# Two product homes in a transformer block's first projection, and waits moved to first use

## The diff under test

- In the L0 projection `q_ps` has two homes of 128 x 1024; the query products alternate between them, and ScalarE's copy into `qs` is gone: the squares and the scaling read PSUM. Products of a tile wait for the scaling two tiles back.
- The null products are a step of their own behind the transposes, and their scores read PSUM.
- ScalarE empties both banks of the turned queries; the copy of two heads into the first-queries tile goes to GpSimd, out of `O`.
- The bias tables are kept in the tile `O`; the stage no longer waits for their store. The waits stand ahead of the first load of the bias and of the first write to `O`.
- In the L2 projection the pairs alternate between the two halves of `q_ps`; key transposes come behind pair 1. The staging tiles live on into the attention, and the wait for the pairs' placing stands at each first use there.
- A square root at the end of the tables' stage and of the experts has the roots' table of functions loaded there.
- Dummy matmuls of `keep_warm` are 256 columns wide in the projection, and more of them.

```diff
@@ bias_tables
-    table = [sb(f"table{l}", [H, TABLE]) for l in range(NL)]
+    homes = keep["O"][0:H, :, :, :].rearrange("p a t n -> p (a t n)")
+    table = [homes[:, at(l, TABLE)] for l in range(NL)]
...
             sp.wait_ge(x_in, 16)
-            for l in range(NL):
-                sp.wait_ge(stored[l], 16)
...
             silu(3)
+            a.activation(std[0][:, 0:1], eps[:, :], ACT.Sqrt)
@@ project
-    q_ps = ps("q_ps", [P, H * DH])
+    q_ps = ps("q_ps", [P, 2, H * DH])
-    warm_ps = ps("warm_ps", [P, ONE_BANK])
+    warm = x_ps[:, 0, KD * P:2 * KD * P]
...
+        def queries_of(t):
+            return q_ps[:, (t + 1) % 2, :]
+        def null_of(t):
+            return x_ps[:, 1, 0:H]
...
-        pair_ps = [q_ps[:, :], tr_ps[:, 0:2, :].rearrange("p a n -> p (a n)")]
+        pair_ps = [q_ps[:, 1, :], q_ps[:, 0, :]]
@@ project, sync
                 sp.wait_ge(second_in, 16 * 2)
-                for n in range(2):
-                    sp.wait_ge(placed[n], 64 * (PAIRS // 2))
@@ project, gpsimd
+            if cosine:
+                pool.wait_ge(ones_made, 1)
+                for t in range(NQ):
+                    pool.wait_ge(emptied[0], 1 + t + 1)
+                    pool.tensor_copy(q2[0:DH, :, at(t, P)], QH[0:DH, 0, t, :].rearrange("p (a n) -> p a n", n=P))
@@ project, vector
-                pipelined(v, NQ, [(low_halves, 0), (norms, 1), (scale, 1), (empty, 0), (null_scores, 1), (values, 1)])
+                pipelined(v, NQ, [(norms, 1), (low_halves, 0), (scale, 1), (null_scores, 1), (values, 1)])
@@ project, scalar
-                wait(a, qn_ready, t - 1)
-                wait(a, null_done, t - 1)
-                a.activation(null_raw[:, t % 2, :], x_ps[:, 1, 0:H], ACT.Copy)
-                a.activation(qs[:, t % 2, :, :], q_ps[:, :].rearrange("p (h n) -> p h n", h=H), ACT.Copy).then_inc(q_taken, 1)
...
-                a.activation(sq[:, :, :], qs[:, t % 2, :, :], ACT.Square).then_inc(sq_ready, 1)
+                a.activation(sq[:, :, :], queries_of(t).rearrange("p (h n) -> p h n", h=H), ACT.Square).then_inc(sq_ready, 1)
...
-                heads = tr16[:, 0, :].rearrange("p (a n) -> p a n", n=P)
-                a.activation(q2[0:DH, :, at(t, P)], heads[0:DH, 0:2, :], ACT.Copy)
+                if t == 0:
+                    for sem_of_table in keep["stored"]:
+                        a.wait_ge(sem_of_table, 16)
                 a.activation(QH[:, 0:HALF // 2, t, :], tr16[:, 0, :].rearrange("p (a n) -> p a n", n=2 * P), ACT.Copy).then_inc(emptied[0], 1)
+                a.wait_ge(turned[1], 1 + t + 1)
+                a.activation(QH[:, HALF // 2:H // 2, t, :], tr16[:, 1, :].rearrange("p (a n) -> p a n", n=2 * P), ACT.Copy).then_inc(emptied[1], 1)
...
-                pipelined(a, NQ, [(high_halves, 0), (squares, 1), (roots, 1), (take_next_q, 2), (empty, 0)])
+                pipelined(a, NQ, [(roots, 1), (next_squares, 2), (high_halves, 1), (empty, 0)])
@@ project, tensor
-                wait(pe, q_taken, t)
-                if t == 0:
+                wait(pe, qn_ready, t - 1)
+                if t == 1:
                     pe.wait_ge(kv_taken, 1)
...
-                pipelined(pe, NQ, [(products, 2), (keys_first, 2), (values, 1), (turn_q, 0)])
-                keep_warm(pe, keep["zeros16"], warm_ps[:, :], 8)
+                pipelined(pe, NQ, [(products, 2), (keys_first, 2), (values, 1), (turn_q, 0), (null_products, 1)])
+                keep_warm(pe, keep["zeros16"], warm, 16)
             else:
-                pair_products(0)
-                turn_keys()
-                for j in range(1, PAIRS):
+                for j in range(PAIRS):
                     pair_products(j)
                     if j == 1:
+                        turn_keys()
                         turn_value()
@@ attend, sync and tensor
+                if not cosine:
+                    sp.wait_ge(keep["placed"][u // 2 % 2], 64 * (u // 4 + 1))
...
+                    if not cosine:
+                        pe.wait_ge(keep["placed"][u // 2 % 2], 64 * (u // 4 + 1))
@@ experts, scalar
+            a.activation(next_root[:, :], z[:, 0:1], ACT.Sqrt)
@@ program, sync's first loads
+                if L == "L0":
+                    for l in range(2):
+                        sp.wait_ge(stored[l], 16)
```

More of the change, by code:

```diff
@@ L125, in keep_warm @@
     for _ in range(n):
-        pe.matmul(out, zeros[:, 0:P], zeros[:, :], start=True, stop=True)
+        pe.matmul(out, zeros[:, 0:P], zeros[:, 0:out.shape[1]], start=True, stop=True)
 def pipelined(eng, tiles, plan):
@@ L605, in bias_tables, with project @@
     sc.close()
-def project(nc, keep, tag, cosine, prepared, first_q, load_first, load_second):
+def project(nc, keep, tag, cosine, prepared, first_q, load_first, load_second, staging=None):
     tiles = NQ = NT
@@ L660, in project @@
     if cosine:
-        qs = sb("qs", [P, 2, H, DH])
         sq = sb("sq", [P, H, DH])
@@ L667, in project @@
         ns = sb("ns", [P, H])
-        null_raw = sb("null_raw", [P, 2, H])
         xT_k = sb("xT_k", [P, KD, NT * P])
         QR = xT_k[:, :, :].bitcast(F16).rearrange("p a (h n) -> p a h n", n=P)
-        q_product, q_taken, sq_ready, ss_ready, nrm_ready, qn_ready, q_hi, q_lo, null_sum, chain = (
-            sem(n) for n in ("q_product", "q_taken", "sq_ready", "ss_ready", "nrm_ready", "qn_ready", "q_hi", "q_lo",
+        q_product, null_made, sq_ready, ss_ready, nrm_ready, qn_ready, q_hi, q_lo, null_sum, chain = (
+            sem(n) for n in ("q_product", "null_made", "sq_ready", "ss_ready", "nrm_ready", "qn_ready", "q_hi", "q_lo",
                              "null_sum", "chain"))
+        def queries_of(t):
+            return q_ps[:, (t + 1) % 2, :]
+        def null_of(t):
+            return x_ps[:, 1, 0:H]
     else:
@@ L676, in project @@
         xT_k = xT
-        pair_hi, pair_lo = ([sb(f"pair_{half}{n}", [P, S], F16) for n in range(2)] for half in ("hi", "lo"))
-        pair_ps = [q_ps[:, :], tr_ps[:, 0:2, :].rearrange("p a n -> p (a n)")]
+        pair_hi, pair_lo = staging
+        pair_ps = [q_ps[:, 1, :], q_ps[:, 0, :]]
         pair_product, pair_split, pair_lo_ready, second_in = (
             sem(n) for n in ("pair_product", "pair_split", "pair_lo_ready", "second_in"))
-        placed = [sem("placed0"), sem("placed1")]
+        placed = keep["placed"]
     HALF = H // 2
@@ L801, in scale @@
                 wait(v, q_hi, t - 1)
-                v.tensor_tensor(qn[:, t % 2, :, :], qs[:, t % 2, :, :], spread(rn[:, :], DH), ALU.mult).then_inc(qn_ready, 1)
+                v.tensor_tensor(qn[:, t % 2, :, :], queries_of(t).rearrange("p (h n) -> p h n", h=H), spread(rn[:, :], DH), ALU.mult).then_inc(qn_ready, 1)
             def low_halves(t):
@@ L808, in low_halves @@
                                        in1=QR[:, t % 2, :, 0:DH], op0=ALU.mult, op1=ALU.subtract).then_inc(q_lo, 1)
-            def empty(t):
-                v.wait_ge(turned[1], 1 + t + 1)
-                v.tensor_copy(QH[:, HALF // 2:H // 2, t, :], tr16[:, 1, :].rearrange("p (a n) -> p a n", n=2 * P)).then_inc(emptied[1], 1)
             def null_scores(t):
-                v.wait_ge(q_taken, t + 1)
-                v.tensor_tensor(ns[:, :], null_raw[:, t % 2, :], rn[:, :], ALU.mult).then_inc(null_sum, 1)
+                v.wait_ge(null_made, t + 1)
+                v.tensor_tensor(ns[:, :], null_of(t), rn[:, :], ALU.mult).then_inc(null_sum, 1)
                 v.wait_ge(null_sum, t + 1)
@@ L870, in _ @@
             a.wait_ge(kv_product, 1)
-            kv = q_ps[:, :].rearrange("p (t n) -> p t n", t=NT)
+            kv = q_ps[:, 0, :].rearrange("p (t n) -> p t n", t=NT)
             a.activation(k_raw[:, :, :], kv[:, :, 0:DH], ACT.Copy)
@@ L886, in place_keys, with squares @@
                 a.activation(K1[:, :], tr16[:, 0, :], ACT.Copy).then_inc(emptied[0], 1)
-            def take_q(t):
+            def squares(t):
                 a.wait_ge(q_product, t + 1)
-                wait(a, qn_ready, t - 1)
-                wait(a, null_done, t - 1)
-                a.activation(null_raw[:, t % 2, :], x_ps[:, 1, 0:H], ACT.Copy)
-                a.activation(qs[:, t % 2, :, :], q_ps[:, :].rearrange("p (h n) -> p h n", h=H), ACT.Copy).then_inc(q_taken, 1)
-            def squares(t):
-                a.wait_ge(q_taken, t + 1)
                 wait(a, ss_ready, t)
-                a.activation(sq[:, :, :], qs[:, t % 2, :, :], ACT.Square).then_inc(sq_ready, 1)
+                a.activation(sq[:, :, :], queries_of(t).rearrange("p (h n) -> p h n", h=H), ACT.Square).then_inc(sq_ready, 1)
             def roots(t):
@@ L929, in pair_high, with next_squares @@
                 a.activation(pair_hi[j % 2][:, :], pair_ps[j % 2], ACT.Copy, scale=Q_SCALE).then_inc(pair_split, 1)
-            def take_next_q(t):
+            def next_squares(t):
                 if t > 0:
-                    take_q(t)
+                    squares(t)
             if cosine:
-                take_q(0)
+                squares(0)
```

(31 more changed lines are left out.)

## What the kernel has to compute

```python
def attention_layer(x, ...):             # L0 and L3; L2 is alike, without l2norm, with a given bias
    xn = ln(x, g_norm)                   # x: 512 x 256 for each batch row
    q = (xn @ Wq).reshape(b, n, 16, 64)  # 16 heads of 64
    k, v = split(xn @ Wkv)               # one head of keys and values, shared by all
    q = l2norm(q) * q_scale
    k = l2norm(k) * k_scale
    sim = einsum('bhid,bjd->bhij', q, k) * 8.0 + rel_pos_bias(n, w0, b0, g0, w1, b1, g1, w2, b2)
    attn = softmax(where(causal, neg, sim))
    return ln(merge_heads(attn @ v) @ Wout, g_out)
x = x + L0(x)      # cosine attention
x = x + L1(x)      # mixture of 8 experts, 2 shared
x = x + L2(x)      # plain attention
x = x + L3(x)      # cosine attention
```

## Where the time went without the edit

| what | before |
| --- | --- |
| median of 3 runs | 852.48 us |
| the three runs | 850.03, 852.48, 867.0 us |
| the profiled execution's own time | 848.15 us |
| its span (slowest core) | 846.4 us |
| PE, DVE, ACT, POOL busy | 90%, 80%, 68%, 49% of the span |
| L0 projection, first instruction to first score of the attention | 61.21 to 131.07 us |
| L2 projection, the same | 443.62 to 493.96 us |

### Its profile

How to read it: one execution, slowest core, us unless ns; L and a number is a source line. 1 busy time by engine, 2 the same in 40 slices (tenths; PEclk the granted TensorE clock), 3 DMA queues, 4 the chain that set the end, 5 groups by cost and what they waited for, 6 DMA issues and landing times. The chain is left out here.

```text
span 846.4 us, 21875 instructions; the slowest of 8 cores (833.3 to 846.4 us)
## 1 busy us (share of the span) xinstructions
PE 758.5 (90%) x7955; PEld 579.6 (68%) x7955; DVE 674.0 (80%) x1498; ACT 577.3 (68%) x1270; POOL 416.5 (49%) x726
## 2 busy tenths in 40 slices
PE   5878887999999979899988979999999988787996
PEld 2425545878888879578875458788888787455775
DVE  7755887999999958477864459999999867566994
ACT  2336677999999955225444259999999832547993
POOL 1900003668888723785660035788887545002651
PEclk9889999999999999999998979999999999879999
DMA  5011003978656400200004849999999320115540
GB/s 139 0 24 35 1 1 60 199 174 193 129 115 119 89 14 2 62 1 1 2 1 136 219 134 249 280 260 246 276 244 249 68 61 23 28 24 153 133 122 14
DMA packets 106475, 90.52 MB, mean 107 GB/s; under 512 B 69444, under 2 KB 88160, under 8 KB 106368
## 3 DMA queue, kind: packets, MB, share of 16 engines
q1 hardware_dynamic: 105328, 88.08, 44.9%
q10 hardware_dynamic: 1040, 1.05, 0.5%
HBM read 67.51 MB, written 0.43 MB: 80 GB/s over the span
## 5 line engine op out<-in xcount | busy, mean ns | idle before, releaser
L1640 DVE CUSTOM_DVE_ANT_0 L2a_prob<-L2a_s_ps,L_bias,NS 128x896 f32<-128x896 f32 (+6 forms) x112 | 88.3, 820 | 2.1 <-PE L2a_s_ps L1554 1.4
L1566 PE MATMUL L2a_t_ps<-ident,L2a_prob 128*128 128x128 f32 x512 | 86.0, 281 | 1.8 <-ACT L2a_prob L1681 1.7
L1681 ACT ACTIVATE L2a_prob<-L2a_prob,L2a_ext 128x896 f32<-128x896 f32 (+6 forms) x112 | 86.3, 774 | 0.4 <-DVE L2a_ext L1640 0.4
L1649 DVE SCALAR_TENSOR_TENSOR L2a_pT_lo<-L2a_t_ps,L2a_pT_hi 128x512 f16<-128x512 f32 x128 | 82.8, 678 | 2.5 <-ACT L2a_pT_hi L1689 2.4
L1681 ACT ACTIVATE L0a_prob<-L0a_prob,L0a_ext 128x128 f32<-128x128 f32 (+6 forms) x112 | 80.1, 726 | 0.0
L1640 DVE CUSTOM_DVE_ANT_0 L0a_prob<-L0a_s_ps,L_bias,NS 128x128 f32<-128x128 f32 (+6 forms) x112 | 78.9, 739 | 1.2 <-PE L0a_s_ps L1554 0.7
L1566 PE MATMUL L0a_t_ps<-ident,L0a_prob 128*128 128x128 f32 x448 | 75.4, 280 | 0.8 <-ACT L0a_prob L1681 0.8
L1649 DVE SCALAR_TENSOR_TENSOR L0a_pT_lo<-L0a_t_ps,L0a_pT_hi 128x512 f16<-128x512 f32 x112 | 71.5, 683 | 4.0 <-ACT L0a_pT_hi L1689 4.0
L1689 ACT ACTIVATE L2a_pT_hi<-L2a_t_ps 128x512 f16<-128x512 f32 x128 | 70.6, 588 | 2.3 <-PE L2a_t_ps L1566 0.7
L1552 PE MATMUL L2a_s_ps<-K,O 128*128 128x512 f16 (+1 forms) x192 | 61.4, 333 | 5.2 <-PEq L106 4.1
L1552 PE MATMUL L0a_s_ps<-K,O 128*128 128x512 f16 (+2 forms) x192 | 58.4, 326 | 4.4 <-DVE L0a_ext L1640 3.4
(11 more groups left out here) (542 smaller groups left out, 2708.4 us busy)
## 6 DMA issues: line engine op xcount, KB each, us to landing
L_bias<-table SPq DMA_DIRECT2D x32, 512.0 KB, 4.9
L_bias<-in_fside_16xSxS SPq DMA_DIRECT2D x16, 512.0 KB, 9.0
L_bias<-in_fside_16xSxS SPq DMA_DIRECT2D x16, 448.0 KB, 5.8
L_bias<-in_fside_16xSxS SPq DMA_DIRECT2D x16, 384.0 KB, 6.7
L_bias<-in_fside_16xSxS SPq DMA_DIRECT2D x16, 320.0 KB, 7.9
L_bias<-in_fside_16xSxS SPq DMA_DIRECT2D x16, 256.0 KB, 5.3
L_first_q<-O SPq DMA_DIRECT2D x28, 128.0 KB, 4.4
Wq<-in_L_cond_Wq SPq DMA_DIRECT2D x3, 1024.0 KB, 5.1
```

Source lines behind the costliest of these rows:

```text
L1566: last = pe.transpose(t_ps[bank][:, j * P:(j + 1) * P], prob[u % 2][:, i * P:(i + 1) * P], ident[:, :])
L1640: v.tensor_tensor_reduce(out=out, in0=score_tile(p), in1=src, scale=unscale, scalar=NS[:, u, r:r + 1], op0=ALU.add, op1=ALU.min, accum_out ...
L1649: v.scalar_tensor_tensor(out=pT_lo[slot][:, :], in0=t_ps[bank][:, :], scalar=P_SCALE, in1=pT_hi[slot][:, :], op0=ALU.mult, op1=ALU.subtrac ...
L1681: a.activation(rows, rows, ACT.Exp, bias=top, scale=-1.0, accum_out=rsum[u % 3][:, r:r + 1]).then_inc(exp_done, 1)
```

## Timing with the edit

| what | before | after |
| --- | --- | --- |
| median of all runs | 855.48 us (5 runs) | 842.41 us (5 runs) |
| runs | 867.0, 850.03, 852.48, 871.85, 855.48 | 861.74, 839.38, 842.88, 842.41, 840.68 |
| ratio to before | | 0.99, 95% interval 0.9855 to 0.9946 |
| profiled execution, its own time and span | 848.15, 846.4 us | 839.38, 837.4 us |
| last table instruction to L0 projection, every core | 3.5 to 3.6 us | 1.5 to 1.6 us |

The change made the kernel 1.0% faster; 1% of 852.48 is 8.5 us. The stage medians give it as 1.9 us in the gap behind the tables, 5.5 us in the L0 projection and 0.3 us (mean 0.7) in the L2 projection, 7.7 us together.

A forecast was written before the change was run, and what follows sets the result against it. It took TensorE in the L0 projection to be paced by ScalarE's copy out of the only product home. Terms 4 + 1.7 + 0.6 + 0.5 + 1.2 - 0.8 = 7.2 us off 852.48 gave 845 us, range 838 to 851.

The forecast's parts named there:

- The step that failed: L0 projection: TensorE idles 0.78 us until ScalarE copies out the only product home; two homes and no copy remove it.
- The size of that term: L0 projection: seven shorter periods would give back 5.5 us; 4 us counted after deductions.
- two deductions: L0 projection: evictions following each other on ScalarE at the end, and the values' split holding the fourth product; 5.5 becomes 4 us.
- The store's wait: Between the tables' stage and the L0 projection: no longer waiting for the store to land takes 1.7 us off.
- The roots' table: Table load of 1.28 us ahead of the first root: moving it gives 0.6 us in L0, 0.5 us in L2.
- Dropping the wait for the pairs' placing: L2 projection, between last issue and first score (3.35 us): no wait for the last pairs' landing gives 1.2 us.
- The front: Start of the L2 projection: the roots' table load moved ahead gives 0.5 us.
- The loss: L2 projection: key transposes come behind pair 1 and ScalarE copies keys first, so pair 2 starts some 0.8 us later.
- The other side: Strongest opposing case, in two parts, pairs' chain and GpSimd's copies: ends at 855 us; no chance of its own given.
- The whole chain of pairs pushed back by 3 us: L2 projection, opposing case: key transposes behind pair 1 delay all eight pairs by 3 us.
- GpSimd's copies holding up VectorE by a microsecond a tile: L0 projection, opposing case: a microsecond in each of eight tiles eats that stage's gain and more.

## Review

### Why the prediction was right, and where not

**The time.** 845 us was forecast from 852.48, a gain of 7.2 us; the measured time was 842.41 us, and the ratio 0.99 (0.9855 to 0.9946) puts the gain at 8.5 us. The range of 838 to 851 us held it. One step gave about the right gain for the wrong reason, and in the L2 projection a gain and a loss were both undersized, so that the sum came so near is in part luck.

**The main cause.** The new form of the L0 projection brought more than half of the gain, and most of that comes from the order of its steps. In the old order ScalarE squared a tile and then at once took the root of its sum, while VectorE made the low half of the tile before and only then that sum: ScalarE stood idle 1.48 us in each tile, and with the copies behind it the loop was 5.73 us long. In the new order the root of one tile comes ahead of the next tile's square, the wait is gone, and TensorE's own work sets a period of 4.83 us. With that stage alone put back as it was, it took 68.4 us instead of 63.9, that is 4.5 us. Of these the new form without its second home gave 3.0 us: with one product home and ScalarE's copy kept, the period was 4.84 us, the stage 65.4 us and the whole kernel at 0.987 of before. With the order went the second eviction onto ScalarE, the first queries' copy onto GpSimd and the null products behind the transposes. Only two small copies, 0.3 us a tile, left ScalarE's loop by this, so at least 0.6 of the 0.9 us a tile are the wait's, by an estimate from the rows; none of these moves was run by itself. The second home beside the copy gave 0.4 us more (65.0 us) and leaving the copy out the last 1.0 us. With the old order and two homes the period stayed at 5.73 us and the kernel at 0.9953.

**The step that failed** said: TensorE is paced by others and stands 0.78 us idle "until ScalarE has copied the only product home out to SBUF", and with two homes and no copy the idle goes. The 0.78 us and TensorE's own work (4.95 us, 4.83 measured) were read rightly, but the copy only ended the wait. It came late because ScalarE stood behind VectorE's sum. The copy put back beside two homes left the period at 4.83 us and cost 1.0 us once, in the tail. What two homes buy is that the copy can be left out at all: with neither copy nor second home the stage took 114.4 us. The Trainium skill, "PSUM — Partial Sum Buffer", section "Engine vs sequencer instructions", has the queues of ScalarE and VectorE as strictly first in, first out; the trace agrees: with the old order and two homes TensorE had finished the next product and its null products at 101.35 us, and the copy still began only at 103.46 us, behind the root's wait of 1.48 us.

**The size of that term.** From the keys' copy on, the stage shrank from 60.5 to 55.6 us in the mean, 4.9 us, where 4 were forecast. But it came from other places than the forecast had them. Seven shorter periods were named, with two deductions, for the fourth product and for the end. Only the last three periods gained 0.9 us each, 2.7 us together; the products before gained nothing (6.73 us before, 6.68 after, in the step in which VectorE splits the values), as forecast. The end was forecast as a loss and gave 2.2 us: 18.3 us before and 16.1 us after from the start of the last product to the first score. The two evictions in a row cost 0.4 us there (3.7 to 4.1 us from the last transposes to the first score), but the tiles ahead of them had neither the wait for the sum nor the copy; with the copy back the stretch took 17.1 us.

**The store's wait**, forecast at 1.7 us, gave 1.9 us in the gap on every core, and something that was not forecast: TensorE idle 2.35 us instead of 4.29 us kept its clock. With the wait alone put back, the granted clock was 0.50 and keys and values came 0.9 us later, so that on cores that keep their clock the wait's move was worth 2.8 us. That is the good case. After the same 2.35 us the clock fell on 21 of the 48 cores of the six kernels without the wait, 6 of which took the keys 9.0 or 9.1 us and 15 of which 10.7 to 10.9 us after the stage's start, not 8.3. The mean was 9.2 us, and with the wait 9.6, so the clock's part was 0.4 us in the mean. The trace of the changed kernel, with seven good cores of eight, shows the good case.

**The roots' table** moved ahead, forecast at 0.6 us here: mis-sized, as by itself it gave nothing. With the load ahead but the store's wait in place, ScalarE took the keys 9.2 us after the stage's start on the two best cores of a die, as in the kernel before (9.0 to 9.6 us); only with both changes was it 8.3. The dummies at the lower clock held the transposes back as long as the load had: they began 2.55 us after the stage's start in both kernels. How the gain divides where the clock stays full is open, as no run moved the wait and kept the load. The Trainium skill, "ScalarE: Activation LUTs", section "What ACT_TABLE_LOAD costs", measures the load at 1283 ns plus a drain of about 1380 ns, 2.66 us in all. The trace agrees with the load, 1.28 us; here, on an idle ScalarE, the root started 1.30 us after the load began, so the measurement counts and not the larger sum.

**The L2 projection.** Dropping the wait for the pairs' placing was undersized: forecast at 1.2 us, it gave 1.1 us on the cores of the two timelines (3.35 us to 2.29 us from last issue to first score), but 2.0 us in the mean of the eight cores (4.2 to 2.3 us). The front gave 0.7 us in the median (8.6 to 7.9 us to the keys' copy; mean 1.0), forecast 0.5. The loss was undersized too: 0.8 us was forecast for the keys' transposes behind pair 1. Pair 2 did start 0.9 us later (14.8 us behind the keys' copy instead of 13.9), but the chain lost more behind it, and the last issue came 2.3 us later in the mean (38.4 us behind the keys' copy instead of 36.1). So from the keys' copy to the first score the stage went from 40.3 to 40.6 us in the mean (39.2 to 40.6 us in the median) although the placing wait was gone. In the trace ScalarE waits for a DMA out of the same staging tile (4.69 us before pair 2 is split). That this burst of pairs 0 and 1 is the cause was read from the trace and not tested.

**The other side** had two parts. The whole chain of pairs pushed back by 3 us came nearly in full, with the 2.3 us just told; the gains elsewhere covered it. GpSimd's copies holding up VectorE by a microsecond a tile did not come: the low half, which VectorE makes beside GpSimd's copy, took 1.22 us against 1.23 before, and the scaling 1.22 or 1.23 us in each tile before and after.

### What to carry to other kernels

Where an engine goes back and forth with another within a tile (square here, sum there, root here), put the dependent step one tile later in the program, ahead of the next independent one: here that, with some small steps moved along with it, was worth 0.9 us of 5.73 us a tile, with one product home as before. A releaser named in the trace is only the last link; before adding a buffer for it, look at what that releaser itself waited for. A gain at one place hides losses at others when only the sum is compared: in the L2 projection a gain of 2.0 us and a loss of 2.3 us stood against each other. What a shorter idle time of TensorE gives back in clock has to be read over many cores, since it came on 27 of 48 cores here.

### What the runs showed of the hardware

What TensorE did first after an idle time ran at the lower clock on some cores and not on others, and starting earlier could lose by it. After the change the first product starts before keys and values are taken, and TensorE then waits 3.27 us for the keys. The windows of after, core 2 (idle; key transposes; second product):

```profile
75.20:78.30 3.10, 0.00 (x0) 0.00 (x0) 2.19 (x5) 1.86 (x3) 0.00 (x0) 1.00 0.00 0
78.30:79.50 1.20, 1.13 (x16) 1.13 (x17) 1.17 (x3) 0.67 (x2) 0.00 (x0) 0.79 0.00 0
79.50:82.00 2.50, 2.50 (x6) 1.14 (x4) 2.17 (x5) 0.77 (x2) 1.26 (x1) 0.50 0.00 0
```

The second product took 5.09 us at a granted clock of 0.50 (1.2 GHz) where it took 3.65 us before, after an idle time of 1.42 us. On the other cores it was 4.7 to 5.0 us, but on one it stayed at 3.65 us after the same 3.27 us, and that core needed 55.0 us from the keys' copy to the first score where the others needed 55.7. After the 1.42 us the product took 3.65 us on all 16 cores of the kernel before and of the one with the L0 projection as before.

In the old order with two homes, where TensorE waits 2.92 us, the second product took 4.6 to 5.7 us on seven cores, and from the keys' copy to the first score they needed 61.7 to 62.8 us. The eighth, with 3.65 us, needed 60.1 us, as all cores do with one home (60.2). So the first product made early cost that stage 1.6 us by the clock of the second.

And with the same code at the front, the kernel with the copy put back had five cores that reached the keys' copy 10.7 or 10.8 us after the stage's start and three at 8.2 or 8.3: with the same idle time of 2.35 us ahead, the clock fell on some cores and not on others, worth 2.5 us.
